# Second convolution of a graph layer: from twenty-three 512-column products for two outputs to forty 256-column products for four

## What was changed

The second convolution now makes four neighbouring outputs together, each 256 wide. Its inputs are the difference of `h` at distance 2 (`e2_f`), differences of that at distance 1 (four phases, `ee`), differences of `h` at distance 1 (`he`, two phases) and `h` itself (one phase). Nine sets of 4 or 5 tap matrices, 40 in all, replace four sets of 5 or 6, 23 in all; each matrix is again three matmuls. They go in five stages, alternating between the two banks; each stage has a read-out on VectorE. `c` is rounded in one piece of 1024 instead of two of 512, on ScalarE and VectorE. The 17 tap matrices come in another order and are combined on ScalarE and VectorE in the first sample.

```diff
-GROUPS = -(-TAPS // 3)
-FULL = TAPS // 3
+STEPS4 = TAPS // 4
...
-    T = N // 2
+    T = N // 4
...
@@ TensorE: the passes
-            M2, M1, M3, M0 = (2, 2, 0, GROUPS), (1, 1, 0, GROUPS), (3, 0, 1, FULL), (0, 0, 0, GROUPS)
-            conv_until = (14, 15, 17, 24, 37, 43, 56, len(conv_passes))
...
+            stages = (stage(((C00, EE, STEPS4 + 1), (C02, EE + 1, STEPS4))),
+                      stage(((C20, EE + 2, STEPS4), (C22, EE + 3, STEPS4))),
+                      stage(((W11, H3, STEPS4 + 1),)),
+                      stage(((W10, HE, STEPS4 + 1), (W12, HE + 1, STEPS4))),
+                      stage(((W01, E2, STEPS4 + 1), (W21, E2 + 1, STEPS4))))
...
+            conv_until = (24, 26, 30, 42, 64, 75, 97, len(conv_passes))
+            conv_until_last = (24, 26, 30, 42, 70, 97, len(conv_passes), len(conv_passes))
...
+            def conv_mm(bank, q, k, d, t, s, begins, ends):
+                at = bank * BANK + q * T
+                return pe.matmul(ps_c[:, at:at + T], w_at(w_lo if s == 2 else w_hi, k, t),
+                                 (d_lo if s == 1 else d_hi)[:, d, t:t + T], start=begins, stop=ends)
...
+                    if opens and g == 0:
+                        pe.wait_ge(ee_lo_set, b + 1)
+                        pe.wait_ge(y_inner_set, b)
+                    if opens and g == 1:
+                        pe.wait_ge(y_outer_set, b)
+                    if opens and g == 2:
...
+                        pe.wait_ge(h3_lo_set, b + 1)
+                        pe.wait_ge(y_corner_set[0], b + 1)
+                    if opens and g == 3:
...
+                        pe.wait_ge(he_lo_set, b + 1)
+                        pe.wait_ge(y_corner_set[1], b + 1)
+                    if opens and g == 4:
...
+                        pe.wait_ge(e2_lo_set, b + 1)
+                        pe.wait_ge(y_mid_set, b + 1)
...
@@ ScalarE
-            def copy_m2(n):
...
+            def c_high(n, prev):
...
+                act.activation(c_f[:], ab[:], ACT.Relu, bias=dv[:, SH2:SH2 + 1]).then_inc(c_f_set, 1)
+                act.activation(by_four(c_hi[:]), ab[:], ACT.Relu, bias=dv[:, SH2:SH2 + 1]).then_inc(c_hi_set, 1)
...
@@ VectorE: the read-outs
+            def y_corners(n, p, k, first):
...
+                dve.scalar_tensor_tensor(out=ab[:, 2 * k:2 * k + 2, :],
+                                         in0=ps_c[:, bank:bank + BANK].rearrange("p (b u) -> p b u", b=2),
+                                         scalar=dv[:, SC2:SC2 + 1], in1=by_four(x_f[p][:])[:, 2 * k:2 * k + 2, :],
+                                         op0=ALU.mult, op1=ALU.add).then_inc(y_corner_set[k], 1)
...
+            def y_mid(n, p):        # one 256-wide part to all four outputs
+            def y_inner(n, p):      # two parts, each to two outputs, one instruction
+            def y_outer(n, p):      # two parts, each to two outputs, two instructions
+            def c_low(n):           # the rest of c, 1024 wide
...
@@ VectorE: batch
+                    if c == 0 and not first:
+                        y_outer(b - 1, 1 - p)
...
                     if c == 0 and not first:
-                        add_m0_or_m3(b - 1, 0)
+                        c_low(b - 1)
                         n_low(b - 1)
...
+                        y_corners(b, p, 0, first)        # c == 3, after pre_n
...
+                        y_corners(b, p, 1, first)        # c == 4, after blend_n
...
+                    if c == 5:
+                        y_mid(b, p)
...
+                    if c == 7 and not last:
+                        y_inner(b, p)
+                    if c == 7 and last:
+                        y_outer(b, p)
...
+                    if c == 7 and last:
+                        c_low(b)
...
@@ GpSimd: batch
-                    differences(b, 1)
-                    d_low(b, 1)
-                    differences(b, 0)
...
-                add_x(b, p, first)
...
-                c_odd_low(b)
+                he(b)
+                he_and_h3_low(b)
...
+                e2_low(b)
+                if not last:
+                    e2(b + 1)
```

More of the change, by code:

```diff
@@ L37 @@
 PAD = TAPS // 2
-GROUPS = -(-TAPS // 3)
-FULL = TAPS // 3
+STEPS4 = TAPS // 4
+TAP_ORDER = [4 * t + r for r in range(4) for t in range(STEPS4)] + [TAPS - 1]
+PAD_R = PAD + 4
 EPS = 1e-5
@@ L55 @@
 W_C2 = W_IHN + 3 * P
-W_RAW = W_C2 + TAPS * P
-W_U = [W_C2 + k * GROUPS * P for k in range(4)]
-W_ALL = W_U[3] + FULL * P
+C00, C02, C20, C22, W10, W11, W12, W01, W21 = range(9)
+W_16 = W_C2 + 9 * STEPS4 * P
+W_ALL = W_16 + P
+EE, E2, HE, H3 = 0, 4, 6, 8
 (G1, B1, M1, V1, G2, B2, M2, V2, BI_R, BI_Z, BI_N, BH_R, BH_Z, BH_N) = range(14)
@@ L72, in build @@
     LPB = NC // SLOTS
[L73 to L74 removed]
+    T = N // 4
+    DW = T + STEPS4
+    HW = N + PAD + PAD_R
     with ExitStack() as ctx:
@@ L101, in build @@
         x_gate = sb("x_gate", [P, N])
[L102 to L105, removed]
+        h_f = sb("h_f", [P, HW])
+        e2_f = sb("e2_f", [P, HW - 2])
+        d_f = sb("d_f", [P, 4, DW])
+        d_hi = sb("d_hi", [P, 9, DW], F32R)
+        d_lo = sb("d_lo", [P, 9, DW], F32R)
         msg = [sb(f"msg{p}", [P, N]) for p in range(2)]
@@ L146, in build, with w_at, w_slots, by_four @@
         ps_m = pb("ps_m", [P, N])
[L148 to L154, removed]
+        def w_at(w, k, t):
+            at = W_16 if t == STEPS4 else W_C2 + (k * STEPS4 + t) * P
+            return w[:, at:at + P]
+        def w_slots(w, k0, k1, step=1):
+            slots = w[:, W_C2:W_16].rearrange("p (k m) -> p k m", k=9)
+            return slots[:, k0:k1:step]
+        def by_four(t):
+            return t.rearrange("p (u r) -> p r u", r=4)
+        ee_in = [by_four(e2_f[:, k:k + 4 * DW]) for k in (0, 1)]
+        he_in = [by_four(h_f[:, k:k + 4 * DW])[:, 0:2, :] for k in (2, 3)]
+        e2_used = by_four(e2_f[:, 0:4 * DW])[:, 1::2, :]
+        h3_used = by_four(h_f[:, 0:4 * DW])[:, 3:4, :]
         hn_last = h_f[:, 0:N]
@@ L289, in batch @@
                     store(b - 1)
+                if first:
+                    sp.wait_ge(w_lo_set, 1)
+                    sp.wait_ge(w16_lo_set, 1)
+                    sp.wait_ge(w_gates_lo_set, 2)
             runs(sp, batch)
@@ L346, in _ @@
-            conv_until_first = (19, 26, 30, 33, 43, 52, 60, len(conv_passes))
-            conv_until = (14, 15, 17, 24, 37, 43, 56, len(conv_passes))
-            bank_of = {1: 0, 2: 1, 0: 0, 3: 1}
-            def conv2_first(n0, n1):
-                for n in range(n0, n1):
[L352 to L406, removed]
+            def stage(parts):
+                return [(k, d, t, s, q, i == 0 and s == 0, t == n - 1 and s == 2)
+                        for q, (k, d, n) in enumerate(parts) for i, t in enumerate(range(n)) for s in range(3)]
@@ new lines, in _ @@
+            stages = (stage(((C00, EE, STEPS4 + 1), (C02, EE + 1, STEPS4))),
[3 more added lines that the diff above has]
+                      stage(((W01, E2, STEPS4 + 1), (W21, E2 + 1, STEPS4))))
+            conv_passes = [(g, n == 0, n == len(passes) - 1, *rest)
+                           for g, passes in enumerate(stages) for n, rest in enumerate(passes)]
@@ new lines, in _ @@
+            corners = ((C00, 0), (C22, 1), (C02, 0), (C20, 1))
+            corner_passes = ([(k, g, t, 0) for k, g in corners for t in range(STEPS4)] + [(C00, 0, STEPS4, 0)]
+                             + [(k, g, t, 1) for k, g in corners for t in range(STEPS4 + (k == C00))]
+                             + [(k, g, t, 2) for k, g in sorted(corners) for t in range(STEPS4 + (k == C00))])
+            conv_until_first = (17, 28, 40, 51, 66, 84, 102, len(conv_passes))
+            conv_until = (24, 26, 30, 42, 64, 75, 97, len(conv_passes))
@@ new lines, in _, with corners_first @@
+            conv_until_last = (24, 26, 30, 42, 70, 97, len(conv_passes), len(conv_passes))
[3 more added lines that the diff above has]
+                                 (d_lo if s == 1 else d_hi)[:, d, t:t + T], start=begins, stop=ends)
+            def corners_first(n):
+                k, g, t, s = corner_passes[n]
+                if n == 0:
+                    pe.wait_ge(ee_hi_set, 1)
+                    pe.wait_ge(w_pos_hi_set, 1)
+                if s == 0 and k == C02 and t == 0:
+                    pe.wait_ge(w_neg_hi_set, 1)
+                if s == 0 and t == STEPS4:
+                    pe.wait_ge(w16_hi_set, 1)
+                if s == 1 and k == C00 and t == 0:
+                    pe.wait_ge(ee_lo_set, 1)
+                if s == 2 and k == C00 and t == 0:
+                    pe.wait_ge(w_pos_lo_set, 1)
+                if s == 2 and k == C00 and t == STEPS4:
+                    pe.wait_ge(w16_lo_set, 1)
+                if s == 2 and k == C02 and t == 0:
+                    pe.wait_ge(w_neg_lo_set, 1)
+                ends = s == 2 and t == STEPS4 - (k != C00)
+                last = ends and k in (C02, C22)
+                mm = conv_mm(g, k % 2, k, EE + k, t, s, s == 0 and t == 0 and k in (C00, C22), last)
```

(164 more changed lines are left out.)

329 lines of the change are left out of this document (139 added, 190 removed).

## What the kernel has to compute

```python
# x: 8 x 1024 x 128, mask = adj: 8 x 1024 x 1024 of 0 and 1, all float32
xc = jnp.transpose(x, (0, 2, 1))
h = jax.nn.relu(_bn(_conv1d(xc, conv1_w, 0), bn1_g, bn1_b, bn1_m, bn1_v))     # 1 tap
h = _bn(_conv1d(h, conv2_w, 8), bn2_g, bn2_b, bn2_m, bn2_v)                   # 17 taps, 128 -> 128
x_conv = jnp.transpose(jax.nn.relu(h + xc), (0, 2, 1))
s = x @ w_se.T + b_se                                                         # 3 columns
A = jnp.exp(-(sq[:, :, None] + sq[:, None, :] - 2.0 * s @ s^T)) * mask
x_nmp = A @ jax.nn.relu(x @ w_msg.T + b_msg)
# a GRU cell: input concat(x_conv, x_nmp), state x; gates r, z, n
out = layernorm(x + (1.0 - z) * nn_ + z * x)
```

## The kernel as it stood

| | before |
|---|---|
| time, median of 3 runs | 430.01 us (429.78 to 430.35) |
| the profiled execution: its time / its span | 429.81 us / 428.0 us |
| TensorE matmul (PE) busy | 410.9 us, 96% |
| VectorE (DVE) busy | 307.6 us, 72% |
| ScalarE (ACT) busy | 231.5 us, 54% |
| GpSimd (POOL) busy | 227.0 us, 53% |
| chain that ended last, by engine | PE 83%, DVE 8%, issue 3%, ACT 3%, POOL 3% |
| its largest line | PE `ps_c` L404, 25% of the span |

### Profiler output for the unedited kernel

How to read it: one execution, slowest core, us unless ns; L and a number is a source line. 1 busy time by engine, 2 the same in 40 slices (tenths; PEclk the granted TensorE clock), 3 DMA queues, 4 the chain that set the end, 5 groups by cost and what they waited for, 6 DMA issues and landing times.

```text
span 428.0 us, 5314 instructions
## 1 busy us (share of the span) xinstructions
PE 410.9 (96%) x1730; PEld 304.0 (71%) x1730; DVE 307.6 (72%) x486; ACT 231.5 (54%) x286; POOL 227.0 (53%) x107
## 2 busy tenths in 40 slices
PE   8899899999999999999999999999999999999891
PEld 7766567777777777777777777777777777776580
DVE  6899856787568964789567875679657895665565
ACT  3645664546663476445855466634864458452532
POOL 1031834882379553894349823795538943452402
PEclk9999999999999999999999999999999999999996
DMA  7544152123613353212721336122532136330101
GB/s 244 230 148 147 49 198 82 67 98 123 222 51 98 99 157 137 95 52 98 245 88 59 98 124 219 49 98 98 180 114 98 49 101 194 99 99 1 49 2 49
DMA packets 21438, 48.23 MB, mean 113 GB/s; under 512 B 2096, under 2 KB 11056, under 8 KB 21296
## 3 DMA queue, kind: packets, MB, share of 16 engines
q1 hardware_dynamic: 21424, 48.05, 33.8%
HBM read 43.85 MB, written 4.19 MB: 112 GB/s over the span
## 4 chain that ended last, share of the span: by engine, by line
PE 83%; DVE 8%; issue 3%; ACT 3%; POOL 3%; ACTq 0%; POOLq 0%; DVEq 0%
PE ps_c L404 25%; PE ps_m L307 23%; PE ps_n L337 16%; PE ps_s L319 6%; PE ps_n L333 4%; DVE a_f L800 2%; PE ps_m L420 2%; PE ps_m L467 1%; ACT a_f L603 1%; PE ps_n L526 1%; PE ps_s L307 1%; DVE d_f L1008 1%; POOL rstd L1209 1%; PE ps_c L307 1%; PE ps_s L420 1%
## 5 line engine op out<-in xcount | busy, mean ns | idle before, releaser
L800 DVE TENSOR_TENSOR a_f<-a_f,adj_ring 128x1024 f32<-128x1024 f32 x64 | 111.8, 1747 | 79.8 <-ACT a_f L603 79.7
L603 ACT ACTIVATE a_f<-ps_s 128x1024 f32<-128x1024 f32 x64 | 65.5, 1024 | 89.1 <-PE ps_s L319 88.4
L337 PE MATMUL ps_n<-a_f,msg 128*128 128x512 f32 x200 | 93.9, 592 | 0.0
L1228 POOL TENSOR_TENSOR d_lo<-d_f,d_hi 128x1038 fp32r<-128x1038 f32 x21 | 62.8, 2990 | 57.0 <-ACT d_hi L630 57.0
L404 PE MATMUL ps_c<-d_hi,w_hi 128*128 128x512 f32 x161 | 63.5, 394 | 1.1 <-DVE ab L1024 1.1
L404 PE MATMUL ps_c<-d_lo,w_hi 128*128 128x512 f32 x161 | 64.5, 401 | 0.0
L404 PE MATMUL ps_c<-d_hi,w_lo 128*128 128x512 f32 x161 | 63.8, 396 | 0.0
L1224 POOL TENSOR_TENSOR d_f<-h_f 128x1038 f32<-128x1038 f32 x21 | 58.8, 2800 | 0.7
L319 PE MATMUL ps_s<-score_r,score_l 128*128 128x512 f32 x128 | 56.1, 519 | 2.3 <-ACT a_f L603 2.3
L337 PEld LDWEIGHTS ps_n<-a_f,msg 128*128 128x128 f32 x200 | 37.8, 189 | 28.3 <-issue 24.0
L1209 POOL TENSOR_TENSOR rstd<-rstd,neg_half 128x8 f32<-128x8 f32 (+1 forms) x9 | 15.1, 1681 | 55.4 <-DVE rstd L957 55.4
(11 more groups left out here) (219 smaller groups left out, 775.7 us busy)
## 6 DMA issues: line engine op xcount, KB each, us to landing
adj_ring<-adjT_in SPq DMA_DIRECT2D x64, 512.0 KB, 3.3
x_f<-xT_in SPq DMA_DIRECT2D x8, 512.0 KB, 3.9
x_gate<-xT_in SPq DMA_DIRECT2D x8, 512.0 KB, 4.5
out<-gates SPq DMA_DIRECT2D x15, 256.0 KB, 2.5
gates<-w_c_in SPq DMA_DIRECT2D x1, 1088.0 KB, 5.8
gates<-w_ih_in SPq DMA_DIRECT2D x2, 192.0 KB, 7.1
out<-gates SPq DMA_DIRECT2D x2, 128.0 KB, 1.9
gates<-w_hh_in SPq DMA_DIRECT2D x1, 192.0 KB, 7.2
```

The source lines that it names most:

```text
L337: mm = pe.matmul(o, msg[p][:, c * P:(c + 1) * P], r, start=(c == 0), stop=(c == NC - 1))
L603: act.activation(a_f[c % ABUF][:], ps_s[:], ACT.Exp, scale=-1.0).then_inc(exp_done, 1)
L800: dve.tensor_tensor(a_f[c % ABUF][:], a_f[c % ABUF][:], adj_ring[:, c % SLOTS, :], ALU.mult).then_inc(masked, 1)
L1228: pool.tensor_tensor(d_lo[d][:], d_f[:], d_hi[d][:].bitcast(F32), ALU.subtract).then_inc(d_lo_set[d], 1)
```

## Timing with the edit

Run time went up by 2.4%.

| | before | changed |
|---|---|---|
| time, median | 430.18 us (429.78 to 431.09) | 440.87 us (439.94 to 441.65) |
| ratio | | 1.0245 [1.0219, 1.0271] |
| profiled execution: time / span | 429.81 / 428.0 us | 439.94 / 438.2 us |

The kernel became slower by 10.7 us, where 420 us had been forecast. From the page of the changed kernel: the span, the busy times, the 40 slices for TensorE and its granted clock, and the chain that ended last.

What follows compares the result with a forecast made beforehand. TensorE was taken to bound the kernel: 430.0 - 10.5 (convolution over eight samples) - 1.4 (tail wait) + 2 (short waits) gives 420 us, between 413.5 and 427, with 0.83 for faster.

Steps and rivals of the forecast that it cites:

- The 2 us: Whole kernel: allowance of 2 us added for short waits at new bank hand-overs and in the first sample.
- The matmuls: Second convolution: 120 matmuls at 0.122 us, 14.6 us a sample (14.2 to 15.2), instead of 69 taking 16.0.
- VectorE still fits: Each sample: with longer read-outs and wider `c_low`, VectorE has some 40 of 48.5 us, which still fits.
- disturbed less: VectorE: less disturbance, as GpSimd loses two half-wide additions and a third of its differences; no separate size given.
- half a microsecond: VectorE's work in each sample: the wider `c_low` adds half a microsecond.
- Most of the 1.4 us in the tail should go: Last sample: `c` is finished inside its chunks, removing most of TensorE's 1.4 us wait on `c_lo`.
- The way named for a slower result: Each sample: TensorE waits 2 us more at `y_mid` and `hn_act`, about 434 us; slower overall had chance 0.12.

## Review

### Why the prediction was wrong

The prediction was 420 us, from TensorE's time alone: 120 matmuls of 256 columns at 0.122 us for 69 of 512 columns at 0.232 us, 1.3 us less in each of eight samples, less a wait in the tail, plus 2 us for short waits at the new bank hand-overs and in the first sample. The kernel took 440.87 us, 10.7 us more than before.

Two steps failed. The 2 us hold no price for summing the tap matrices in the first sample, and leaving that out gave 10.0 us. And the new instructions of VectorE and ScalarE were priced by rows with denser operands; letting them reach neighbouring elements instead of every fourth one gave another 11.0 us.

- **The matmuls: right.** They start 0.119 us apart, so a sample needs 14.3 us in place of 16.0. Halving the width costs nearly nothing here, two narrow ones (0.238 us) against one wide one (0.232 us).
- **"VectorE still fits": right as a sum, and no argument.** The forecast was some 40 of 48.5 us a sample. In a stretch of 50 us of the loop VectorE was busy for 36.79 us against 36.38 before. As forecast, it was also disturbed less: GpSimd was busy for 20.87 us there instead of 31.28, and VectorE's multiplication by the mask took 1575 ns on average instead of 1747; that the one brings the other was not tested. The cost came by where VectorE's work stood and how long single instructions took.
- **Main cause, first half: the tap sums in the first sample.** The prediction put "the first sample" and all new hand-overs together at 2 us. The weights must be summed, rounded and split once, on VectorE and ScalarE, while these also bring up the first masks and exponentials. The kernel before does this too, with 6.0 us of VectorE instead of 9.8, but there ScalarE makes the first read-out, at 28.3 us; now the first read-outs stand behind the sums in VectorE's order. They slipped to 39.5 us, TensorE waited 5.0 us for them, and the second sample began 8.5 us later than before. With the sums left out altogether the kernel took 430.86 us, 10.0 us less. With them kept, and only TensorE's third stage of the convolution moved behind the next sample's first convolution, it took 434.25 us: letting that work go ahead of the wait gives back 6.6 of the 10.0 us.
- **Main cause, second half: the step of four elements.** Four outputs side by side mean that `x`, `c` and the differences are reached in every fourth float32, 16 bytes apart. The prediction priced the read-outs and the wider `c_low` by instructions on denser operands: "half a microsecond" more for `c_low`, the rest of `c`. It took 2.05 us in place of 0.69 for half the width, the rounding to `c_hi` 2.12, the first read-outs 1.12 each in place of 0.74. With neighbouring elements and the same amount of work these were 1.23, 1.14 and 0.74, and the kernel took 429.88 us, 11.0 us less: in the profiled executions 1.5 us of it in the first sample, 4.6 in the loop and 3.9 in the last. In the loop TensorE waited 0.6 us a sample for the gate `hn` on ScalarE; the loop gained 0.95 us a sample on average, and without the step 1.72.
- **Both left out:** 420.27 us, 20.6 us less, so the two costs are separate. They turned a gain of 10 us into a loss of 10.7. That this kernel takes the 420 us that were forecast is luck: it leaves out tap sums that the kernel before pays for, and it loses some 5 us in the last sample, where the forecast had a gain of 1.4.
- **"Most of the 1.4 us in the tail should go": wrong in sign.** The wait for `c_lo`, the rest of the last sample's `c`, grew to 3.5 us. The last read-out stood behind other VectorE work, and then 1.16, 2.11 and 2.00 us followed one another on two engines. Moving the read-out and the rounding forward gave 2.3 us (438.60 us), and nothing once the sums and the step were gone (420.45 against 420.27 us): the wait moved to another operand, `a_lo`. Without sums and step the last sample still takes 5 us more than before, 3.0 us of it in TensorE's waits and 1.5 in matmuls at half clock behind them. Finishing the convolution early took away the 13 matmuls that TensorE had worked on before while `a_lo` was made.
- **The way named for a slower result** was 2 us more in each sample at the third read-out (`y_mid`) and at the gate `hn`. The loop shows 0.6 us a sample at `hn`. The waits at `y_mid` come to 1.6 us in the whole launch. The loop gained less than forecast, but the loss was in the first and last sample.

The Trainium skill, page "SBUF — State Buffer", section "Door 1: The DMA port swizzle (why `[64,N]` ≈ `[32,N]`)", says that "SBUF has **16-byte cachelines**", that full rate wants at least two accesses in a row to the same one, and that one can step four float32 for free. The trace agrees with the rule, and not with the figure if that is read as a step of four: on ScalarE and VectorE a step of four float32, 16 bytes, took 1.9 and 1.7 times as long (2117 against 1141 ns, 2046 against 1226 ns), while the kernel before wrote `c_hi` with a step of two elements in 750 ns beside 721 ns for `c_f` without one, both 512 wide:

```profile
L662 ACT ACTIVATE c_hi<-ab,dv 128x512 fp32r<-128x512 f32 x16 | 12.0, 750 | 0.0
L661 ACT ACTIVATE c_f<-ab,dv 128x512 f32<-128x512 f32 x16 | 11.5, 721 | 3.4 <-DVE ab L1024 2.0 <-POOL c_lo L1233 1.5
```

### What to carry to other kernels

Price a change in the loop, in the first pass and in the last pass separately: work done once is cheap in the average and dear where everything waits for it, and an in-order stream that waits for it delays all that stands behind. When outputs are interleaved more finely, look at the byte step of every operand that gets it and take its price from a row with the same step, not the same width. When two engines' sums fit and the kernel still gets slower, cut both traces at the same event in each pass and see which pass lost; take an event of the engine that bounds the kernel, as an event of another one can have changed its place. Before work is finished earlier, look whether it was filling a wait.

### What the runs showed of the hardware that was not expected

- Float32 operands with a step of four elements: 2117 against 1141 ns on ScalarE (1024 wide, the write has the step), 2046 against 1226 ns on VectorE (the write and one read), 1125 against 743 ns on VectorE (512 wide, one read from SBUF; the other is in PSUM). GpSimd's difference of 1040 elements lost less, 3201 against 2808 ns.
- The pause of 5.0 us in the first sample was followed by TensorE at half clock, 1.2 GHz: between 41 and 46 us the granted clock is 0.50, and the 256-column matmuls start 0.21 us apart instead of 0.119. After the 3.5 us in the tail it is 0.50 again from 415 to 418 us. With the sums and the step left out, the wait of 1.8 us in the tail was followed by half clock too, with 512-column matmuls 0.425 us apart instead of 0.233. A wait is paid a second time in this way. In the kernel before, matmuls stayed 0.233 us apart behind its wait of 1.4 us.

```profile
41.00:46.00 5.00, 5.00 (x18) 4.42 (x19) 1.81 (x2) 0.79 (x1) 0.00 (x0) 0.50 0.30 105
415.00:418.00 3.00, 2.66 (x6) 2.17 (x7) 1.48 (x3) 0.00 (x0) 0.00 (x0) 0.50 0.00 0
```
